# An attention stage on eight cores: units four slots sooner, another order of query tiles, turning behind the projection, a sum that reads PSUM

## The chip, the cores and the metric

One Trainium2 chip, all 8 cores, one launch. Cores 0 to 3 work on the first sequence of the batch, cores 4 to 7 on the second; each core of a die ends with another 128 rows of the output. Nothing is passed between cores: every core computes the first layer for its whole sequence. The metric is the device time in microseconds of the slowest core, from the start to the end of the kernel.

## The reference

Two decoder layers, each an attention, a second mixing step and a feed-forward part, each with a residual sum and a normalisation. The diff touches the first attention alone (the rest is left out here):

```python
qkv = jnp.einsum('btc,oc->bto', x, w_attn)            # T = 512, C = 1024, 32 heads of 32
q, k, v = jnp.split(qkv, 3, axis=-1)
q, k = _apply_rope(q, cos, sin), _apply_rope(k, cos, sin)
scores = jnp.einsum('bhqd,bhkd->bhqk', q, k) / jnp.sqrt(hd)
attn = jax.nn.softmax(jnp.where(causal, scores, -jnp.inf), axis=-1)
y = jnp.einsum('bhqk,bhkd->bhqd', attn, v)
# prefix: 10 adapter rows through the same w_attn give ak, av
ascores = gating[0] * jax.nn.softmax(jnp.einsum('bhqd,xhkd->bhqk', q, ak) / jnp.sqrt(C), axis=-1)
y = y + jnp.einsum('bhqk,xhkd->bhqd', ascores, av)
return jnp.einsum('btc,oc->bto', y, w_proj)           # then x = layernorm(x + this)
```

Products are made to nearly 32-bit accuracy with 16-bit operands: each operand is split into a high half and the rest (the low half), and three products are summed.

## The kernel before

The program runs three stages one behind the other: `stage_attention0`, `stage_dense`, `stage_layer1`, with a barrier of all engines between them. Inside a stage each engine has its own list of instructions, written out by hand, and semaphores order them; an engine works through its list strictly in order.

**Slots.** The first stage is laid out over slots `s` from 0 to SLOTS - 1. The heads come in NG = 8 groups of G = 4 heads. A group of slots, a round, has ROUND = 16 slots, one for each of the 4 x 4 pairs of a head and a query tile of 128 rows. Round `lg` projects q, k and v of group `lg` (`project`, L268 to L292): in each slot six of the 24 products of a 128-row tile, so tile t of the sequence is projected in the slots 4t to 4t + 3 of its round. The projections of all groups fill the slots 0 to 127. Behind them lies what this document calls the tail: only attention is left, with the column sums (`context_sums`, L372) and the first steps of the output projection (`project_out`, L384) at fixed slots from 132 and from 140 on.

**Units and windows.** A unit `u` is one head and one query tile; four units (four heads) of the same tile are a window `w`. Unit `u` starts in slot START + u, and its parts follow with fixed distances: scores in pairs in the even slots on TensorE (`scores`, L319), the biased maximum on VectorE (`biased_scores`, L519, the instruction of L524), two exponentials on ScalarE one slot later (L483 writes the high half, L484 the full value in PSUM), the low half on VectorE two slots later (`split_lo`, L70), the turning DMA of both halves on SyncE's queue three slots later (`turn_probs`, L219, L224), and the product with v on TensorE seven slots later (`attend`, L336). A query tile t needs 128(t + 1) keys, so the tiles differ in length by up to four times. ORDER says which tile comes in which window of a group; it was (3, 0, 2, 1).

Scores need the turned q and k of their group. `turn_qk` (L308) turns tiles 0 and 1 in slot 10 of the round and tiles 2 and 3 in slot 2 of the next one; GpSimd rotates q and k before (`rope`, L661), ScalarE writes the high half (`qk_hi`, L453), VectorE the low half (`qk_lo`, L565), in the slot behind. The projections of tiles 1 and 3 and `turn_qk` share one PSUM bank, so the projection that starts in slot 12 of a round waits for that low half too.

**Finished windows.** Three windows' distance behind, a window is finished: `prefix_attend` (L395) adds the prefix's part in PSUM, VectorE normalises (`normalise`, L527 to L540), TensorE turns the result (`turn_y`, L401), and ScalarE and VectorE write its halves into yT (L500, L630), which the output projection reads. `attend` of a window waits for the low half of the window two before it, as they share a bank.

**Others in the same slots.** From round 1 on GpSimd splits the next group's weights (`weights`, L648 and L650, both in SBUF) and issues their loads. In the slots of PREP_AT ScalarE and VectorE prepare pieces of the context and of the output projection's weights (`piece`; VectorE's split of a projection piece is an L70 whose inputs and output are all in SBUF). SyncE's list has, slot by slot, the turn of a unit, the load of a piece, and in slot ROUND * NG the four loads of x (L258), 512 KB each.

Of the kernel before, what the change touches and what calls it, by code (L numbers as in the profile page):

```python
# [16 lines left out]
F32 = mybir.dt.float32  # L17
# [3 lines left out]
ALU = mybir.AluOpType  # L21
# [3 lines left out]
P = 128  # L25
# [7 lines left out]
G = 4  # L33
NG = NH // G
# [44 lines left out]
def stage_attention0(nc, m, d):  # L79
    with ExitStack() as ctx:  # L80
# [3 lines left out]
        WK = KT // 4  # L84
        ROUND = G * TT
        UNITS, WINS = NG * ROUND, NG * TT
        START = ROUND + G
        SLOTS = START + UNITS + 3 * G
        ORDER = (3, 0, 2, 1)
        EXP, LOW, TURN, ATTEND = 1, 2, 3, 7  # L90

        LIN, SC, OB = m.ps[0:2], m.ps[2:6], m.ps[6:8]
# [21 lines left out]
        tot, rc = sb("tot", [P, 2 * TT, 2, G], F32), sb("rc", [P, 2, 2, G], F32)  # L114
        anm, ab, aprobs = sb("anm", [P, TT * G], F32), sb("ab", [P, TT, GP], F32), sb("aprobs", [P, TT, GP], F32)
        apT_h, apT_l = sb("apT_h", [GP, 2, TT, P], F16), sb("apT_l", [GP, 2, TT, P], F16)
        y, ya = sb("y", [P, 2, P], F32), sb("ya", [P, P], F32)

        STAGING = 2
        p_st = (m.xo[:, :], m.xoT[:, :, :].rearrange("p k t -> p (k t)"))  # L120
# [48 lines left out]
        PRODUCTS = 3 * KT  # L169
        SHARE = PRODUCTS // G  # L170
        PS_AT, PT_AT = G, G + 2
        PREFIX_AT = (12, 14)
        AVT = slice(2 * P, 3 * P)
        QK_AT = (10, ROUND + 2)

# [33 lines left out]
        with nc.Block() as block:  # L209
            @block.sync  # L210
            def _(sp):
# [37 lines left out]
                for s in range(SLOTS):  # L249
                    if (u := unit(s, TURN)) is not None:  # L250
                        turn_probs(u)
                    ago = s - LOADS
                    if ago in PREP_AT and PREP_AT[ago] + STAGING < PIECES:
                        load_piece(PREP_AT[ago] + STAGING)
                    if s == ROUND * NG:
                        sp.wait_ge(w_lo, 4 * (NG - 2))
                        for t in range(TT):
                            sp.dma_start(m.x[:, t, :], d["x"][t * P:(t + 1) * P, :]).then_inc(x_in, 16)  # L258
# [3 lines left out]
            def _(pe):  # L262
# [56 lines left out]
                def scores(u):  # L319

                    w, n = u // G, key_len(u)
                    g = w // TT
                    q = slice(tile_of(w) * P, (tile_of(w) + 1) * P)
                    if u % ROUND == 0:
                        pe.wait_ge(qkt_lo, 2 * (g + 1))
                    wait(pe, exp_lo, u - 2)
                    for p in range(3):
                        for j in (u % G, u % G + 1):
                            rows = slice(j * HD, (j + 1) * HD)
                            mm = pe.matmul(SC[j][:, 0:n], (qkT_l if p == 2 else qkT_h)[rows, g % 2, 0, q],  # L330
                                           (qkT_l if p == 1 else qkT_h)[rows, g % 2, 1, 0:n],
                                           start=(p == 0), stop=(p == 2), tile_position=(j * HD, 0))
                            if p == 2:
                                mm.then_inc(s_ready, 1)
# [60 lines left out]
                def prefix_attend(w):  # L395
                    g = w // TT
                    pe.wait_ge(at_lo, g + 1)
                    three(OB[w % 2][:, YP], apT_h[:, g % 2, w % TT, :], apT_l[:, g % 2, w % TT, :], avz_h[:, g % 2, :], avz_l[:, g % 2, :],
                          True, True).then_inc(ap_done, 1)
# [5 lines left out]
                for s in range(SLOTS):  # L405
                    j, at, lg = s % G, s % ROUND, lg_of(s)
                    if j % 2 == 0 and (u := unit(s, 0)) is not None:
                        scores(u)
                    if (u := unit(s, ATTEND)) is not None:
                        attend(u)  # L410
                    if j == 0 and (w := window(s, 2)) is not None:
                        prefix_attend(w)
                    if j == 0 and (w := window(s, 3)) is not None:
                        turn_y(w)
                    if lg is not None:
                        project(lg, s % ROUND // G, j * SHARE, (j + 1) * SHARE)
                        if at in PREFIX_AT:
                            project_prefix(lg, PREFIX_AT.index(at))
                    for part in qk_part(s):
                        if s == QK_AT[0]:  # L420
                            pe.wait_ge(const_in, 16 * 7)
                        turn_qk(*part)
                    if s in COLS_AT:
                        context_sums(COLS_AT[s])
                    if s in PROJ_AT:
                        project_out(PROJ_AT[s])
                    if (g := attending(s, PS_AT)) is not None:
                        prefix_scores(g)
                    if (g := attending(s, PT_AT)) is not None:
                        turn_prefix_probs(g)  # L430
# [81 lines left out]
            def _(dve):  # L512
# [14 lines left out]
                def normalise(w):  # L527
# [6 lines left out]
                    wait(dve, yt_ready, w - 1)  # L534
                    dve.reciprocal(rc[:, i, :, :], tot[:, w % (2 * TT), :, :]).then_inc(o_step, 1)
                    dve.wait_ge(o_step, base + 1)
                    dve.tensor_tensor(four(y[:, i, :]), four(OB[i][:, Y]), over(0), ALU.mult).then_inc(o_step, 1)
                    dve.tensor_tensor(four(ya[:, :]), four(OB[i][:, YP]), over(1), ALU.mult).then_inc(o_step, 1)
                    dve.wait_ge(o_step, base + 3)
                    dve.tensor_tensor(y[:, i, :], y[:, i, :], ya[:, :], ALU.add).then_inc(y_done, 1)  # L540

                def prefix_softmax(g):
                    dve.wait_ge(as_ready, g + 1)
# [1358 lines left out]
```

## Time and profile before

| what | value |
|---|---|
| median of the runs | 630.48 us (3 runs, 625.42 to 634.51) |
| profiled execution, its own time | 629.83 us |
| its span, first to last instruction, slowest core (2) | 628.0 us |
| spans of the eight cores | 616.8 to 628.0 us |
| TensorE busy | 526.1 us, 84% |
| VectorE busy | 445.1 us, 71% |
| ScalarE busy | 339.1 us, 54% |
| GpSimd busy | 286.0 us, 46% |
| granted TensorE clock, mean of core 2 | 0.907 |

A profile is of one execution, on the slowest core. A row of a view names a line of the kernel, the engine (PE is TensorE, DVE VectorE, ACT ScalarE, POOL GpSimd, SP SyncE; PEld is TensorE's loading of weights), the operation, what it writes and reads, the shape and the count; in brackets is how long the engine stood before it and what ended that. Matmuls are pipelined and their ends are modelled. The granted clock is a share of full speed, 1.00 being 2.4 GHz and 0.50 being 1.2 GHz. All rows are of core 2.

### The profile page before, as it was taken

Reading aid. Unit: us, or ns where it says so; the run is one execution under the profiler, and the core shown is the slowest. Engines: PE = TensorE matmul, PEld = TensorE weight load, DVE = VectorE, ACT = ScalarE, POOL = GpSimd, SP = SyncE. Lnnn points to the kernel's source line nnn. Section 1 sums busy time; section 2 is a strip of 40 time slices with the busy share of each in tenths; the row PEclk is TensorE's granted clock in tenths of the full one; section 3 lists DMA queues with packets and bytes.
Section 4 is the critical chain, followed back from the end, with each engine's and each line's share of the span. In section 5 each row is a group of like instructions: output and inputs, shape, how many; then the busy total and the mean of one; then the engine's idle time right before and its main releaser. Section 6 shows DMA issues by size and latency. Waiting matters only on the chain. (4 is left out here: it accounts for less than half of the span.)

```text
span 628.0 us, 12999 instructions; the slowest of 8 cores (616.8 to 628.0 us)
## 1 busy us (share of the span) xinstructions
PE 526.1 (84%) x4748; PEld 314.9 (50%) x4748; DVE 445.1 (71%) x1079; ACT 339.1 (54%) x794; POOL 286.0 (46%) x340
## 2 busy tenths in 40 slices
PE   3759999999999999979699799999888797898542
PEld 1434555555555555534335345554786574894220
DVE  3657878888888788765536987788538696875664
ACT  4537776867787777645226223212239793756030
POOL 0585958685868563400029751133327660305220
PEclk9996989998999899967878799999987899779965
DMA  8756978889888645494443360000099913449200
GB/s 231 236 176 128 201 133 175 159 177 141 178 154 181 123 73 100 85 209 80 72 191 117 118 256 14 1 1 2 8 321 325 285 71 118 170 184 215 53 1 33
DMA packets 101552, 86.29 MB, mean 137 GB/s; under 512 B 90096, under 2 KB 91504, under 8 KB 99952
## 3 DMA queue, kind: packets, MB, share of 16 engines
q1 hardware_dynamic: 99024, 72.60, 45.9%
q0 software_dynamic: 2464, 12.85, 8.2%
q8 instruction: 38, 0.62, 0.4%
q14 instruction: 26, 0.21, 0.1%
HBM read 66.29 MB, written 0.52 MB: 106 GB/s over the span
## 5 line engine op out<-in xcount | busy, mean ns | idle before, releaser
L289 PE MATMUL bank<-a_w_h,xT 128*128 128x384 f16 x512 | 150.7, 341 | 13.8 <-DVE a_w_l L70 9.7
L483 ACT ACTIVATE a_probs<-bank,a_nmax 128x512 f16<-128x512 f32 (+3 forms) x128 | 67.8, 530 | 65.6 <-DVE a_nmax L524 58.8
L524 DVE CUSTOM_DVE_ANT_0 bank<-bank,a_bias 128x512 f32<-128x512 f32 (+3 forms) x128 | 60.5, 510 | 39.6 <-PE bank L330 29.9
L289 PE MATMUL bank<-a_w_l,xT 128*128 128x384 f16 x256 | 87.6, 342 | 0.0
L289 PEld LDWEIGHTS bank<-a_w_h,xT 128*128 128x128 f16 x512 | 51.7, 101 | 48.4 <-DVE a_w_l L70 11.7
L484 ACT ACTIVATE bank<-bank,a_nmax 128x512 f32<-128x512 f32 (+3 forms) x128 | 64.5, 504 | 0.0
L70 DVE SCALAR_TENSOR_TENSOR a_probs<-bank,a_probs 128x512 f16<-128x512 f32 (+3 forms) x128 | 60.8, 480 | 4.1 <-ACT bank L484 4.1
L668 POOL TENSOR_TENSOR a_t<-a_qk,a_cos 128x256 f32<-128x256 f32 x32 | 24.4, 762 | 71.9 <-ACT a_qk L448 52.7
L264 PE MATMUL bank<-a_v_h,a_probsT 128*128 128x32 f16 x320 | 38.2, 181 | 5.3 <-DMA a_probsT<-a_probs 3.3
L857 PE MATMUL bank<-s,yT_h 128*128 128x512 f16 x100 | 35.9, 446 | 6.6 <-DVE de_sums L1099 4.2
L650 POOL TENSOR_TENSOR a_w_l<-x,a_w_h 128x768 f16<-128x768 f32 x24 | 40.1, 1669 | 2.0
L264 PEld LDWEIGHTS bank<-a_v_h,a_probsT 128*128 128x128 f16 x320 | 27.3, 97 | 26.1 <-issue 15.1
L857 PE MATMUL bank<-de_w_h,xT 128*128 128x512 f16 x128 | 39.4, 379 | 0.0
L265 PE MATMUL bank<-a_v_l,a_probsT 128*128 128x32 f16 x320 | 36.9, 177 | 0.0
L266 PE MATMUL bank<-a_v_h,a_probsT 128*128 128x32 f16 x320 | 36.9, 177 | 0.0
L753 POOL TENSOR_TENSOR de_rstd<-de_ve,de_half 128x1 f32<-128x1 f32 x12 | 6.6, 552 | 64.8 <-DVE de_ve L734 64.8
L672 POOL TENSOR_TENSOR a_t<-a_qk,a_sin 128x128 f32<-128x128 f32 x64 | 32.1, 522 | 0.0
L330 PE MATMUL bank<-a_qkT_h 32*128 32x512 f16 (+3 forms) x128 | 20.2, 312 | 13.1 <-DVE a_qkT_l L70 9.7
L289 PEld LDWEIGHTS bank<-a_w_l,xT 128*128 128x128 f16 x256 | 25.5, 100 | 10.0 <-issue 1.5
L442 ACT ACTIVATE a_w_h<-x 128x768 f16<-128x768 f32 x32 | 26.9, 845 | 3.7 <-DMA x<-in_w_attn 3.7
L648 POOL TENSOR_SCALAR x<-x 128x768 f32<-128x768 f32 x24 | 25.1, 1048 | 7.3 <-ACT a_w_h L442 7.2
L265 PEld LDWEIGHTS bank<-a_v_l,a_probsT 128*128 128x128 f16 x320 | 27.3, 97 | 1.5 <-issue 0.3
(313 smaller groups left out, 1509.4 us busy)
## 6 DMA issues: line engine op xcount, KB each, us to landing
x<-in_w_attn POOLq DMA_DIRECT2D x24, 384.0 KB, 4.7
de_p_st<-in_w_base SPq DMA_DIRECT2D x8, 512.0 KB, 4.8
s<-in_w_q SPq DMA_DIRECT2D x1, 4096.0 KB, 13.8
l_s<-in_w_xq SPq DMA_DIRECT2D x4, 1024.0 KB, 10.4
l_s<-in_w_o SPq DMA_DIRECT2D x1, 4096.0 KB, 16.3
s<-in_w_xk SPq DMA_DIRECT2D x1, 4096.0 KB, 26.9
l_s<-in_ctxT SPq DMA_DIRECT2D x1, 4096.0 KB, 13.8
x<-in_w_attn SPq DMA_DIRECT2D x8, 384.0 KB, 7.4
```

Source lines behind the costliest of these rows:

```text
L70: return eng.scalar_tensor_tensor(out=out, in0=src, scalar=scale, in1=hi, op0=ALU.mult, op1=ALU.subtract)
L264: pe.matmul(out, lh, rh, start=start, stop=False)
L265: pe.matmul(out, lh, rl, start=False, stop=False)
L266: return pe.matmul(out, ll, rh, start=False, stop=stop)
L289: mm = pe.matmul(LIN[i % 2][:, 0:QKV], m.xT[:, i, k, int(p == 2), :], (w_l if p == 1 else w_h)[:, lg % 2, k, :], start=(n == 0), stop=(n = ...
L442: act.activation(w_h[:, lg % 2, at, :], w_st[:, at, :], ACT.Copy, scale=WS).then_inc(w_hi, 1)
L483: act.activation(probs[:, u % RING, 0:n], SC[u % 4][:, 0:n], ACT.Exp, bias=shift, scale=-1.0).then_inc(exp_hi, 1)
L484: act.activation(SC[u % 4][:, 0:n], SC[u % 4][:, 0:n], ACT.Exp, bias=shift, scale=-1.0, accum_out=tot[:, w % (2 * TT), 0, u % G:u % G + 1] ...
L524: dve.tensor_tensor_reduce(SC[u % 4][:, 0:n], SC[u % 4][:, 0:n], bias[:, T - n:T], -1.0, BIG, ALU.add, ALU.min, nmax[:, u % RING:u % RING ...
L650: pool.tensor_tensor(w_l[:, lg % 2, at, :], w_st[:, at, :], w_h[:, lg % 2, at, :], ALU.subtract).then_inc(w_lo, 1)
L672: pool.tensor_tensor(o2[:, :, :, z * h:(z + 1) * h], src[:, :, :, (1 - z) * h:(2 - z) * h], sn, ALU.mult).then_inc(rope_part, 1)
L857: mm = pe.matmul(bank(n, h)[:, :], lhs(k, int(z == 2)), (rhs_l if z == 1 else rhs_h)[:, k, halves(h)], start=(i == 0), stop=(last and i == ...
```

## The change

- START is ROUND and no longer ROUND + G: every unit comes four slots sooner, and SLOTS is four less. The column sums, the steps of the output projection, the prefix's scores and the turning of q and k keep their slots.
- ORDER is (0, 3, 2, 1). Tile 0 comes first and needs only the first half of the turned q and k; a second wait stands ahead of the group's second window.
- Turning a finished window stands behind the slot's projection in TensorE's list, and no longer ahead of it.
- The prefix's first projection moves from slot 12 to slot 13 of a round.
- In `normalise` the first product is written back to PSUM, the second goes to `y`, and the sum reads one input from `y` (SBUF) and one from PSUM. The buffer `ya` is gone.
- The loads of x stand three slots sooner in SyncE's list.

```diff
--- before.py
+++ after.py
@@ -84,9 +84,9 @@
         WK = KT // 4
         ROUND = G * TT
         UNITS, WINS = NG * ROUND, NG * TT
-        START = ROUND + G
+        START = ROUND
         SLOTS = START + UNITS + 3 * G
-        ORDER = (3, 0, 2, 1)
+        ORDER = (0, 3, 2, 1)
         EXP, LOW, TURN, ATTEND = 1, 2, 3, 7
 
         LIN, SC, OB = m.ps[0:2], m.ps[2:6], m.ps[6:8]
@@ -114,7 +114,7 @@
         tot, rc = sb("tot", [P, 2 * TT, 2, G], F32), sb("rc", [P, 2, 2, G], F32)
         anm, ab, aprobs = sb("anm", [P, TT * G], F32), sb("ab", [P, TT, GP], F32), sb("aprobs", [P, TT, GP], F32)
         apT_h, apT_l = sb("apT_h", [GP, 2, TT, P], F16), sb("apT_l", [GP, 2, TT, P], F16)
-        y, ya = sb("y", [P, 2, P], F32), sb("ya", [P, P], F32)
+        y = sb("y", [P, 2, P], F32)
 
         STAGING = 2
         p_st = (m.xo[:, :], m.xoT[:, :, :].rearrange("p k t -> p (k t)"))
@@ -169,7 +169,7 @@
         PRODUCTS = 3 * KT
         SHARE = PRODUCTS // G
         PS_AT, PT_AT = G, G + 2
-        PREFIX_AT = (12, 14)
+        PREFIX_AT = (13, 14)
         AVT = slice(2 * P, 3 * P)
         QK_AT = (10, ROUND + 2)
 
@@ -252,7 +252,7 @@
                     ago = s - LOADS
                     if ago in PREP_AT and PREP_AT[ago] + STAGING < PIECES:
                         load_piece(PREP_AT[ago] + STAGING)
-                    if s == ROUND * NG:
+                    if s == ROUND * NG - 3:
                         sp.wait_ge(w_lo, 4 * (NG - 2))
                         for t in range(TT):
                             sp.dma_start(m.x[:, t, :], d["x"][t * P:(t + 1) * P, :]).then_inc(x_in, 16)
@@ -322,6 +322,8 @@
                     g = w // TT
                     q = slice(tile_of(w) * P, (tile_of(w) + 1) * P)
                     if u % ROUND == 0:
+                        pe.wait_ge(qkt_lo, 2 * g + 1)
+                    if u % ROUND == G:
                         pe.wait_ge(qkt_lo, 2 * (g + 1))
                     wait(pe, exp_lo, u - 2)
                     for p in range(3):
@@ -410,10 +412,11 @@
                         attend(u)
                     if j == 0 and (w := window(s, 2)) is not None:
                         prefix_attend(w)
+                    if lg is not None:
+                        project(lg, s % ROUND // G, j * SHARE, (j + 1) * SHARE)
                     if j == 0 and (w := window(s, 3)) is not None:
                         turn_y(w)
                     if lg is not None:
-                        project(lg, s % ROUND // G, j * SHARE, (j + 1) * SHARE)
                         if at in PREFIX_AT:
                             project_prefix(lg, PREFIX_AT.index(at))
                     for part in qk_part(s):
@@ -534,10 +537,10 @@
                     wait(dve, yt_ready, w - 1)
                     dve.reciprocal(rc[:, i, :, :], tot[:, w % (2 * TT), :, :]).then_inc(o_step, 1)
                     dve.wait_ge(o_step, base + 1)
-                    dve.tensor_tensor(four(y[:, i, :]), four(OB[i][:, Y]), over(0), ALU.mult).then_inc(o_step, 1)
-                    dve.tensor_tensor(four(ya[:, :]), four(OB[i][:, YP]), over(1), ALU.mult).then_inc(o_step, 1)
+                    dve.tensor_tensor(four(OB[i][:, Y]), four(OB[i][:, Y]), over(0), ALU.mult).then_inc(o_step, 1)
+                    dve.tensor_tensor(four(y[:, i, :]), four(OB[i][:, YP]), over(1), ALU.mult).then_inc(o_step, 1)
                     dve.wait_ge(o_step, base + 3)
-                    dve.tensor_tensor(y[:, i, :], y[:, i, :], ya[:, :], ALU.add).then_inc(y_done, 1)
+                    dve.tensor_tensor(y[:, i, :], y[:, i, :], OB[i][:, Y], ALU.add).then_inc(y_done, 1)
 
                 def prefix_softmax(g):
                     dve.wait_ge(as_ready, g + 1)
```

## Rows read from the trace of the kernel before

**Rows 1.** Windows: length, busy (count) of PE, PEld, DVE, ACT, POOL, clock, DMA.
```profile
170.59:202.43 31.84, 29.14 (x339) 17.05 (x339) 27.03 (x84) 24.49 (x70) 23.01 (x33) 1.00 0.86 176
235.64:263.84 28.20, 27.71 (x327) 16.59 (x328) 22.35 (x80) 19.15 (x61) 9.97 (x20) 1.00 0.53 95
263.84:314.88 51.04, 37.27 (x357) 19.02 (x358) 29.59 (x108) 23.87 (x77) 3.16 (x9) 0.79 0.57 116
```

**Rows 2.** Tile y: count, duration ns least/median/longest, first and last start.
```profile
L537 DVE TENSOR_TENSOR a_y<-bank,a_rc x32: 290/291/292, 71.6 to 311.2; 128x128 f32<-128x128 f32 x32
L540 DVE TENSOR_TENSOR a_y<-a_y,a_ya x32: 291/292/1696, 72.1 to 311.7; 128x128 f32<-128x128 f32 x32
```

**Rows 3.** Timeline of VectorE in the round of 137 us: start, length, what.
```profile
158.02 1.22 DVE L70 SCALAR_TENSOR_TENSOR s<-xo,s 128x1024 f16<-128x1024 f32 x1
...
160.10 1.70 DVE L540 TENSOR_TENSOR a_y<-a_y,a_ya 128x128 f32<-128x128 f32 x1
```

**Rows 4.** Timeline of GpSimd in the same stretch.
```profile
158.05 1.88 POOL L648 TENSOR_SCALAR x<-x 128x768 f32<-128x768 f32 x1
160.01 1.64 POOL L650 TENSOR_TENSOR a_w_l<-x,a_w_h 128x768 f16<-128x768 f32 x1
```

**Rows 5.** Timeline of TensorE, rounds of 170 and 235 us; in brackets its wait.
```profile
177.18 0.39 PE L330 MATMUL bank<-a_qkT_h 32*128 32x512 f16 x2 [1.17 <-DVE a_qkT_l L70]
...
193.69 0.33 PE L403 MATMUL bank<-ident,a_y 128*128 128x128 f32 x1 [0.52 <-DVE a_y L540]
194.29 0.34 PE L289 MATMUL bank<-a_w_h,xT 128*128 128x384 f16 x1 [0.27 <-DVE a_qkT_l L70]
...
241.44 0.39 PE L330 MATMUL bank<-a_qkT_h 32*128 32x512 f16 x2 [0.38 <-DVE a_qkT_l L70]
```

**Rows 6.** Timeline of ScalarE in the tail, its first exponential of tile 3.
```profile
277.15 0.69 ACT L483 ACTIVATE a_probs<-bank,a_nmax 128x512 f16<-128x512 f32 x1 [6.77 <-DMA a_probsT<-a_probs]
```

**Rows 7.** Timeline of SyncE's queue: its turn in slot 125, and the loads of x.
```profile
257.54 1.20 SPq L224 DMA_TRANSPOSE a_probsT<-a_probs  x1
...
264.26 2.90 SPq L258 DMA_DIRECT2D x<-in_x  x4
```

**Rows 8.** Groups by line and shape, up to 320 us: busy us, mean ns, idle before.
```profile
L70 DVE SCALAR_TENSOR_TENSOR a_probs<-bank,a_probs 128x384 f16<-128x384 f32 x32 | 17.6, 549 | 3.0 <-ACT bank L484 3.0
L524 DVE CUSTOM_DVE_ANT_0 bank<-bank,a_bias 128x384 f32<-128x384 f32 x32 | 17.2, 578 | 15.9 <-ACT bank L484 8.2 <-PE bank L330 7.5
...
L70 DVE SCALAR_TENSOR_TENSOR a_probs<-bank,a_probs 128x128 f16<-128x128 f32 x32 | 8.9, 278 | 0.0
L524 DVE CUSTOM_DVE_ANT_0 bank<-bank,a_bias 128x128 f32<-128x128 f32 x32 | 8.8, 301 | 5.3 <-PE bank L330 5.0 <-issue 0.3
```

**Rows 9.** Timeline of TensorE in slot 18, where it turns q and k.
```profile
42.25 0.66 PE L316 MATMUL bank<-ident,a_r 128*128 128x128 f32 x4 [3.46 <-POOL a_r L676]
```

**Rows 10.** Timeline of TensorE in the tail: turning, first products of pairs, column sum.
```profile
267.45 0.66 PE L316 MATMUL bank<-ident,a_r 128*128 128x128 f32 x4 [0.75 <-POOL a_r L676]
...
269.70 0.60 PE L330 MATMUL bank<-a_qkT_h 32*128 32x512 f16 x2 [1.38 <-DVE a_qkT_l L70]
...
277.43 0.39 PE L330 MATMUL bank<-a_qkT_h 32*128 32x512 f16 x2
...
281.34 0.29 PE L330 MATMUL bank<-a_qkT_h 32*128 32x128 f16 x2
...
283.19 3.41 PE L380 MATMUL bank<-qb,ones 128*128 128x512 bf16 x8 [0.24 <-DVE a_apT_l L70]
...
288.80 0.34 PE L330 MATMUL bank<-a_qkT_h 32*128 32x384 f16 x2
...
298.48 0.28 PE L330 MATMUL bank<-a_qkT_h 32*128 32x256 f16 x2
...
302.28 0.28 PE L330 MATMUL bank<-a_qkT_h 32*128 32x256 f16 x2
```

**Rows 11.** Line L224 from 100 to 235 us: the turning DMAs, issue to landing.
```profile
DMA to landing us min/median/max: 2.3/3.7/7.0
```

## The prediction

> **What bounds the kernel now.** I read the windows of the slowest core first, then the waits of TensorE inside them, then the engine that ended each wait, and last the DMAs of the end of the stage. All that the diff touches lies in the first stage. It projects and attends from 7 to 264 us, and from 264 us it only attends: its tail. In a round (16 slots, one group of four heads) TensorE is the bound: a round of 31.84 us has 29.14 us of it, so 2.70 us are idle. In the last round, of 28.20 us, 0.49 us are idle [rows 1]. What the last round lacks is GpSimd's split of the next weights (L648, L650). The reader is to see the connection in VectorE's sum of a finished tile, L540. Both its inputs are in SBUF; its median is 292 ns and its longest 1696 ns, while L537 beside it, with one input in PSUM, never leaves 290 to 292 ns [rows 2]. The long one runs from 160.10 to 161.80 us, and GpSimd's L650 from 160.01 to 161.65 us [rows 3, 4]: the sum stands until L650 is through. TensorE meets this twice a round: ahead of tile 3's scores it waits 1.17 us for the low half of the turned q and k, which VectorE makes behind L540 (0.38 us in the last round), and eight slots later 0.52 us ahead of turning the finished tile and 0.27 us ahead of the projection [rows 5].
>
> The tail takes 51.04 us, TensorE is busy for 37.27 us of it, at a mean granted clock of 0.79 [rows 1]. Here a chain rules: scores, VectorE, ScalarE, the turning DMA, attend. Its hole is ScalarE's wait of 6.77 us until 277.15 us for a turned tile [rows 6], which queued behind the four loads of x that SyncE issued from 264.26 us on [rows 7].
>
> **The addition.** L537 then writes its product back to PSUM and the sum reads it there. No row shows a VectorE operation of this form with an output in PSUM at 128 columns except L524, 301 ns with one input from PSUM and one from SBUF [rows 8]; the nearest otherwise is L537, 291 ns. Bounds: nothing, or 10 ns for each of 64 operations, 0.6 us in all and not on the path; I take nothing. What it gives: 0.79 us ahead of tile 3's scores (1.17 less 0.38) and the 0.52 and 0.27 us eight slots later, 1.58 us a round, in the five rounds (2 to 6) that have both split weights and finished tiles. The most is the whole difference in idle time, 2.70 less 0.49, 2.2 us a round.
>
> The row of L540 (1.70 us beside L650, 0.29 us alone) is what the Trainium skill says (SBUF — State Buffer, Who interferes with whom): a VectorE instruction with two SBUF inputs is shut out while a GpSimd instruction that reads SBUF holds the shared port, and the other way round. Against the change stands VectorE: DVE Perf Modes, the section on the TRN2 errata, with 62 cycles more for a PSUM source than for an SBUF one; by that estimate 32 sums would cost about 2 us more of VectorE. The rows of L537 (291 ns, PSUM) and of a free L540 (291 ns, SBUF) show no such difference, so the measurement decides.
>
> **The order of tiles.** A round's slots now hold tile 0, 3, 2, 1 and no longer 1, 3, 0, 2: the two longest stand side by side. Tile 3 keeps its slots. In the eight slots behind it VectorE has four biased maxima of 384 keys in place of 128, 4 x (578 - 301) = 1.11 us, and by the slot in which the next tile's scores wait for it two low halves, 2 x (549 - 278) = 0.54 us [rows 8]: it comes 1.65 us later to the low half of q and k on which the projection waits. Of this 1.41 us were L540's stretch, which is gone; 0.24 us remain. It also comes later to the split of a projection piece (L70, at 158.02 us), which has two SBUF inputs; before, that started 0.03 us ahead of L648 and GpSimd stood instead, 1.88 us [rows 3, 4]. Started later it can meet L650 in flight: 0 to 1.64 us. Behind it are queued the low half of a unit (next scores), the normalising and the low half of q and k (next projection). By my walk the split arrives within a few tenths of L650's start, so it meets it in some rounds; since the light tiles 1 and 0 follow and let VectorE catch up, I put 0.24 us on every round and about as much for the collisions. A round then gains 1.58 - 0.48 = 1.1 us, five rounds 5.5 us. Bounds: 5 x 2.2 = 11 us gained, and 5 x (1.58 - 0.24 - 1.64), 1.5 us lost. Turning a finished tile behind the projection and the prefix's projection one slot later cost nothing: the same instructions in the same engine, and ScalarE comes to the turned tile only in the next slot; their worth is in the waits counted already.
>
> **The start.** Four units of 128 keys now run in slots 16 to 19. TensorE waits there 3.46 us for GpSimd's rotation [rows 9], which covers their scores. VectorE's work on them, 4 x (0.301 + 0.278) = 2.3 us [rows 8], falls mostly into the same wait. I take +0.5 us, bounds 0 and +2.3 us.
>
> **The tail.** SyncE's order now has the loads of x three slots sooner. In slot 125 it issued a turn at 257.54 us, lasting 1.20 us, so x starts at 258.7 us in place of 264.26 [rows 7], 5.5 us sooner. Before, the turns queued behind x were through 12.9 us after x's first issue (277.15 less 264.26) [rows 6, 7], so now at 271.6 us. The first of them is unit 107, and TensorE attends to it in slot 130, ahead of turning q and k. That turning stood at 267.45 us and led to tile 3's first scores at 269.70 us [rows 10]; it is 4.2 us late. Tile 3's second pair moves with it, from 277.43 to 281.6 us. The next tile's first scores come 3.91 us after that (281.34 less 277.43), at 285.5 us; they are now tile 2's, which stood at 288.80 us: 3.3 us gained. From there to tile 1's second pair it was 13.48 us, with six steps of the output projection in it, two of which with their slots take 3.80 us (298.48 to 302.28) [rows 10], about 1.45 us for a step alone as an estimate. Now the second column sum (3.41 us [rows 10]) and two steps lie there: 3.41 - 4 x 1.45 = -2.4 us, 11.1 us, so 296.6 us, 5.7 us sooner than 302.28. From those scores to the next stage's first product, with which the window of the tail ends, it was 12.60 us (314.88 less 302.28) [rows 1, 10]. Five steps in place of one now lie in it, 5.8 us more of TensorE, mostly under the chain through the turning DMA; I take 1.7 us on the path. Tail: -4.0 us. Bounds: if x does not hold up unit 107, 4.2 us more, -8.2 us; if all the 5.8 us of steps stay on the path, +0.1 us, and another 2 us if tile 3's and tile 2's work on VectorE doesn't fit under the column sum.
>
> **Sum.** +0.5 - 5.5 - 4.0 = -9.0 us. The profiled execution took 629.83 us (span 628.0 and 1.8 around it), so 620.8 us; it stands 0.65 us under the median of 630.48. The later stages do not change and move as a block.
>
> **The rivals.** Full gain: the split never meets L650 and x holds nothing up. Then +0.5 - 5 x 2.0 - 8.2 us: about 612 us. For it: before, the split of a piece got through at 1.22 us [rows 3]; against it: the long distance of x to its turns.
>
> The stall moves: the split of the piece meets L650 in every round, which takes back 1.64 of 1.58 us, and the tail's steps stay on the path. Start +0.5, rounds 0 to +1.5, tail -4.0 to +0.1: 626 to 632 us. For it: both instructions are of the kind that blocked L540 and L648. By the Trainium skill's rule above (SBUF — State Buffer, Who interferes with whom) whichever starts first holds the port, so the collision is decided by a few tenths of a microsecond.
>
> The turning DMAs come late: slower than before. Tile 3's four transposes are now followed by tile 2's, in the slots of the weight loads. A turn is issued four slots ahead of its use, 4 x 31.84 / 16 = 8.0 us; in the rounds the longest took 7.0 us, the median 3.7 us [rows 11], and nobody waited. From 8.0 us on TensorE waits in order with the projection behind it; 3 us once a round in seven rounds are 21 us, 620.8 + 21 = 642 us. Against it: the bytes of a round stay the same.
>
> **Chances.** Forecast, 614 to 626 us: 0.52. Full gain: 0.20. The stall moves: 0.21. Late turns: 0.07. The range of 611 to 630 us leaves out the outer half of the second, a part of the third and the last, 2 in 10. Two per cent, about what a measurement of this kernel can tell from none, is 12.6 us: faster takes the full gain and the lower edge of the forecast (0.08), 0.28; slower by over 2% is most of the late turns, 0.05; within it 0.67.
>
> **What would show it.** L540 at 0.29 us in all 32, and TensorE's wait ahead of tile 3's scores near 0.4 us in every round: the addition. A split of a piece of 1.5 to 2.8 us in rounds 3 to 6, with a TensorE wait behind it: the collision. Rounds 2 to 6 near 30.7 us. In the tail: the first turn behind x landing near 272 us on the old clock, q and k turned right behind it, and 47 us from the last projection to the next stage. The prediction is wrong if the rounds don't shorten, if turns take over 8 us in the rounds, or if the tail shrinks by over 8 us.

## The result, and the profile after

The kernel after takes 631.72 us (median of 20 runs), the kernel before beside it 630.2 us; the ratio is 1.0057, with a 95% interval of 1.0034 to 1.0079. The change makes the kernel half a per cent slower. 620.8 us were predicted, with a range up to 630: the time lies outside it, and it moved the other way. All rows of after are of core 6, the slowest (span 634.5 us, its own time 636.29 us). The profiled executions of experiments 4 and 9 below fell in a slower state, so their stages are means of cores 4 to 7 alone. In the file after, lines behind `scores` stand two to three further down: the sum is L543, GpSimd's two passes are L651 and L653, a piece's two passes L579 and L581.

First the windows of two full rounds, 3 and 5, of the last round and of the tail, beside [rows 1]:

```profile
111.19:144.58 33.39, 30.22 (x338) 17.84 (x338) 26.15 (x84) 24.80 (x70) 21.91 (x32) 0.95 0.92 165
176.21:207.60 31.39, 28.82 (x337) 17.25 (x338) 26.04 (x84) 24.81 (x70) 21.92 (x32) 1.00 0.84 166
240.45:269.11 28.66, 27.87 (x324) 16.71 (x324) 22.96 (x82) 19.33 (x62) 10.25 (x22) 1.00 0.64 103
269.11:316.28 47.17, 35.02 (x324) 17.85 (x324) 24.44 (x88) 20.51 (x62) 2.88 (x8) 0.76 0.52 104
```

The tail is 3.87 us shorter (51.04 to 47.17), the last round 0.46 us longer, and a full round at a granted clock of 1.00 only 0.45 us shorter (31.84 to 31.39) where 1.1 us were predicted. The other round, 33.39 us, has a mean granted clock of 0.95: inside it the clock fell to 0.50 for a while. Over the eight cores that happened in 11 of the 40 rounds 2 to 6 before and in 22 of them after, in all eight in round 2; such a round is 1.2 to 2.4 us longer than the same round of that kernel on a core at full clock. Where the addition's gain went is seen in a round. The tile y, beside [rows 2]:

```profile
L543 DVE TENSOR_TENSOR a_y<-a_y,bank x32: 286/286/289, 67.5 to 313.2; 128x128 f32<-128x128 f32 x32
```

The tile that holds the output projection's weights, in whose low half the split of a piece is written (same columns):

```profile
L70 DVE SCALAR_TENSOR_TENSOR s<-xo,s x4: 2459/2460/2464, 131.6 to 227.3; 128x1024 f16<-128x1024 f32 x4
```

The timeline of VectorE, where a piece of round 1 and one of round 5 are prepared, beside [rows 3]:

```profile
64.37 2.01 DVE L581 TENSOR_SCALAR qb<-xo 128x1024 bf16<-128x1024 f32 x1
...
195.90 2.46 DVE L70 SCALAR_TENSOR_TENSOR s<-xo,s 128x1024 f16<-128x1024 f32 x1
198.29 0.54 DVE L70 SCALAR_TENSOR_TENSOR a_probs<-bank,a_probs 128x384 f16<-128x384 f32 x1
...
199.49 0.29 DVE L543 TENSOR_TENSOR a_y<-a_y,bank 128x128 f32<-128x128 f32 x1
199.70 0.68 DVE L70 SCALAR_TENSOR_TENSOR a_qkT_l<-bank,a_qkT_h 128x512 f16<-128x512 f32 x1
```

The timeline of GpSimd in the same two places, beside [rows 4]:

```profile
63.87 1.96 POOL L653 TENSOR_TENSOR a_w_l<-x,a_w_h 128x768 f16<-128x768 f32 x1
...
194.72 0.83 POOL L651 TENSOR_SCALAR x<-x 128x768 f32<-128x768 f32 x1
195.64 1.64 POOL L653 TENSOR_TENSOR a_w_l<-x,a_w_h 128x768 f16<-128x768 f32 x1
```

SyncE's queue, the loads of x, beside [rows 7]:

```profile
264.01 2.65 SPq L258 DMA_DIRECT2D x<-in_x  x4
```

And the timeline of TensorE, rounds 1 and 5 and then the tail, beside [rows 5, 10]:

```profile
66.91 0.28 PE L332 MATMUL bank<-a_qkT_h 32*128 32x256 f16 x2 [1.68 <-DVE a_probs L70]
...
182.10 0.39 PE L332 MATMUL bank<-a_qkT_h 32*128 32x512 f16 x2 [0.29 <-DVE a_qkT_l L70]
...
198.89 0.28 PE L332 MATMUL bank<-a_qkT_h 32*128 32x256 f16 x2 [1.40 <-DVE a_probs L70]
...
200.44 0.34 PE L289 MATMUL bank<-a_w_h,xT 128*128 128x384 f16 x1 [0.39 <-DVE a_qkT_l L70]
...
274.47 0.21 PE L264 MATMUL bank<-a_v_h,a_probsT 128*128 128x32 f16 x1 [3.39 <-DMA a_probsT<-a_probs]
...
274.73 1.09 PE L316 MATMUL bank<-ident,a_r 128*128 128x128 f32 x4
...
277.24 0.61 PE L332 MATMUL bank<-a_qkT_h 32*128 32x512 f16 x2 [0.54 <-DVE a_qkT_l L70]
...
287.88 0.50 PE L332 MATMUL bank<-a_qkT_h 32*128 32x384 f16 x2 [0.34 <-DVE a_probs L70]
...
302.31 0.28 PE L332 MATMUL bank<-a_qkT_h 32*128 32x256 f16 x2
```

The addition did what it was to do: the sum is never longer than 289 ns, and the wait ahead of tile 3's scores fell from 1.17 to 0.29 us. But the split of a piece, 1.22 us before [rows 3], takes 2.46 us: it starts 0.26 us behind GpSimd's L653 and stands until that is through at 197.28 us. Behind it in VectorE's list are the low half of a unit, for which the next scores wait 1.40 us, and the low half of q and k, for which the projection waits another 0.39 us. All this falls into slot 12 of the round. It is so in each of the rounds 3 to 6, on core 6 (four splits of 2459 to 2464 ns) and on the others (all 32 take 2454 to 2486 ns). In rounds 1 and 2 a pass of a context piece (L581 in round 1, L579 in round 2, each with one input, in SBUF) stands in the same way, with waits of 1.68 us and, at 100.74 us, of 2.10 us behind it. Behind that last wait, from 102.76 us on, the granted clock of core 6 fell to 0.50.

### The profile page after: what moved, and what is told of

It is laid out like the page before. It is cut to its first block and busy times, and to the rows that moved or that the text cites. A ratio compares the mean times of both kernels' runs of the same rounds, so it can differ in the third digit from the quotient of the medians.

```text
span 634.5 us, 13007 instructions; the slowest of 8 cores (615.5 to 634.5 us)
## 1 busy us (share of the span) xinstructions
PE 525.0 (83%) x4748; PEld 315.5 (50%) x4748; DVE 444.6 (70%) x1079; ACT 341.0 (54%) x794; POOL 279.5 (44%) x340
## 3 DMA queue, kind: packets, MB, share of 16 engines
q0 software_dynamic: 2464, 12.85, 8.2%
## 5 line engine op out<-in xcount | busy, mean ns | idle before, releaser
L289 PE MATMUL bank<-a_w_h,xT 128*128 128x384 f16 x512 | 152.7, 344 | 14.3 <-DVE a_w_l L70 8.7
L486 ACT ACTIVATE a_probs<-bank,a_nmax 128x128 f16<-128x128 f32 (+3 forms) x128 | 68.0, 531 | 53.9 <-DVE a_nmax L527 49.8
L527 DVE CUSTOM_DVE_ANT_0 bank<-bank,a_bias 128x128 f32<-128x128 f32 (+3 forms) x128 | 60.5, 509 | 41.9 <-PE bank L332 37.0
L487 ACT ACTIVATE bank<-bank,a_nmax 128x128 f32<-128x128 f32 (+3 forms) x128 | 64.7, 505 | 0.0
L70 DVE SCALAR_TENSOR_TENSOR a_probs<-bank,a_probs 128x128 f16<-128x128 f32 (+3 forms) x128 | 61.2, 481 | 4.5 <-ACT bank L487 3.8
L653 POOL TENSOR_TENSOR a_w_l<-x,a_w_h 128x768 f16<-128x768 f32 x24 | 39.7, 1656 | 2.0
L860 PE MATMUL bank<-s,yT_h 128*128 128x512 f16 x100 | 32.7, 412 | 5.8 <-DVE de_sums L1102 3.5
L332 PE MATMUL bank<-a_qkT_h 32*128 32x128 f16 (+3 forms) x128 | 20.6, 318 | 15.5 <-DVE a_probs L70 10.0
L289 PEld LDWEIGHTS bank<-a_w_l,xT 128*128 128x128 f16 x256 | 25.7, 101 | 10.5 <-issue 2.2
L675 POOL TENSOR_TENSOR a_t<-a_qk,a_sin 128x128 f32<-128x128 f32 x64 | 30.6, 499 | 0.0
L70 DVE SCALAR_TENSOR_TENSOR l_pT_l<-bank,l_pT_h 128x512 f16<-128x512 f32 x32 | 22.0, 689 | 8.4 <-ACT l_pT_h L1500 8.0
```

The source lines that it names most:

```text
L70: return eng.scalar_tensor_tensor(out=out, in0=src, scalar=scale, in1=hi, op0=ALU.mult, op1=ALU.subtract)
L289: mm = pe.matmul(LIN[i % 2][:, 0:QKV], m.xT[:, i, k, int(p == 2), :], (w_l if p == 1 else w_h)[:, lg % 2, k, :], start=(n == 0), stop=(n = ...
L486: act.activation(probs[:, u % RING, 0:n], SC[u % 4][:, 0:n], ACT.Exp, bias=shift, scale=-1.0).then_inc(exp_hi, 1)
L487: act.activation(SC[u % 4][:, 0:n], SC[u % 4][:, 0:n], ACT.Exp, bias=shift, scale=-1.0, accum_out=tot[:, w % (2 * TT), 0, u % G:u % G + 1] ...
L527: dve.tensor_tensor_reduce(SC[u % 4][:, 0:n], SC[u % 4][:, 0:n], bias[:, T - n:T], -1.0, BIG, ALU.add, ALU.min, nmax[:, u % RING:u % RING ...
L653: pool.tensor_tensor(w_l[:, lg % 2, at, :], w_st[:, at, :], w_h[:, lg % 2, at, :], ALU.subtract).then_inc(w_lo, 1)
```

## The experiments

**Theory.** The addition is worth its 1.6 us a round; the new order brings VectorE 1.2 us later to the piece, into GpSimd's subtraction in flight, and that gives the gain back. **Rivals:** VectorE has too much to do behind two long tiles, whoever else is at work; or the PSUM form of the sum, the order of turns, or the loads of x take the time.

The traces' stages, as means over the cores: the time between the first projection products of successive rounds, from the last projection to the next stage's first product (tail), and that product's start. A star marks the mean of cores 4 to 7; the others are of all eight. Over all eight the next stage starts at 308.09 us in experiment 4 and at 296.95 us in experiment 9. The means hold the rounds with a fallen clock too.

| kernel | rounds 0, 1 | round 2 | rounds 3 to 6 | round 7 | tail | next stage at | ratio to before (95%) |
|---|---|---|---|---|---|---|---|
| before | 66.06 | 31.97 | 129.15 | 28.19 | 49.83 | 312.51 | 1 |
| after | 69.30 | 33.80 | 128.55 | 28.66 | 46.59 | 314.54 | 1.0057 (1.0034 to 1.0079) |
| 1 addition alone | 66.05 | 30.81 | 119.01 | 28.14 | 50.30 | 301.66 | 0.9858 (0.9802 to 0.9913) |
| 2 no addition | 69.81 | 35.98 | 141.24 | 28.66 | 48.03 | 331.10 | 1.0313 (1.0260 to 1.0366) |
| 3 pieces late | 65.01 | 30.64 | 120.62 | 29.11 | 47.14 | 299.89 | 0.9829 (0.9784 to 0.9874) |
| 4 weights early * | 67.02 | 30.60 | 123.66 | 28.66 | 47.90 | 305.00 | 0.9874 (0.9810 to 0.9939) |
| 5 light tile behind | 68.92 | 33.12 | 121.66 | 28.42 | 45.80 | 305.19 | 0.9851 (0.9795 to 0.9907) |
| 6 before, pieces late | 66.73 | 31.98 | 127.93 | 28.97 | 49.95 | 312.86 | 0.9977 (0.9907 to 1.0046) |
| 7 turns first | 68.57 | 33.51 | 129.28 | 28.59 | 47.27 | 314.52 | 1.0010 (0.9980 to 1.0040) |
| 8 x late | 70.50 | 33.80 | 129.06 | 28.66 | 44.65 | 313.64 | 0.9985 (0.9949 to 1.0020) |
| 9 pieces late, x spread * | 67.54 | 30.27 | 120.24 | 29.10 | 43.45 | 297.81 | 0.9729 (0.9681 to 0.9777) |
| 10 addition, x spread | 65.43 | 30.81 | 119.08 | 28.13 | 50.25 | 301.13 | 0.9861 (0.9802 to 0.9921) |

**1. The addition alone**, on the kernel before:

```diff
-                    dve.tensor_tensor(four(y[:, i, :]), four(OB[i][:, Y]), over(0), ALU.mult).then_inc(o_step, 1)
-                    dve.tensor_tensor(four(ya[:, :]), four(OB[i][:, YP]), over(1), ALU.mult).then_inc(o_step, 1)
+                    dve.tensor_tensor(four(OB[i][:, Y]), four(OB[i][:, Y]), over(0), ALU.mult).then_inc(o_step, 1)
+                    dve.tensor_tensor(four(y[:, i, :]), four(OB[i][:, YP]), over(1), ALU.mult).then_inc(o_step, 1)
...
-                    dve.tensor_tensor(y[:, i, :], y[:, i, :], ya[:, :], ALU.add).then_inc(y_done, 1)
+                    dve.tensor_tensor(y[:, i, :], y[:, i, :], OB[i][:, Y], ALU.add).then_inc(y_done, 1)
```

> The kernel before with one edit: the sum of a finished tile reads one product from PSUM; order, start, x loads as before. If the addition is worth what the prediction says (1.58 us in each of rounds 2 to 6), the time falls by about 8 us, to 622 to 624 us, the sum stays at 0.29 us in all 32 tiles, and TensorE's wait ahead of tile 3's scores falls from 1.17 to about 0.4 us. Rival 1, the stall only moves to the split of a projection piece even with the old order, since VectorE reaches that split 1.4 us earlier: 628 to 631 us, with splits of 1.7 to 2.9 us. Rival 2, the PSUM form of the sum is itself dear: 631 to 634 us.

620.21 us, ratio 0.9858: 8.9 us gained (0.0142 of 628.9). The sum is 286 to 289 ns in all 32 tiles, the longest split of a piece 1.25 us, and the wait ahead of tile 3's scores 0.39 us. A round of 31.84 us becomes one of 29.64 us, both at a granted clock of 1.00:

```profile
167.96:197.60 29.64, 28.80 (x338) 17.03 (x338) 24.87 (x84) 24.45 (x70) 23.99 (x33) 1.00 0.87 183
```

TensorE's longest wait in the rounds 3 to 6 is 0.40 us here, and the clock fell in none of them, on no core. The addition is worth somewhat more than was predicted, and with the old order the split of the piece stays ahead of GpSimd. Both rivals of the expectation fall.

**2. The kernel after without the addition** (the reverse of the diff above).

> The kernel after with the sum of a finished tile back on two SBUF operands; order, start, x loads as after. If the addition gains 0.8 to 1.6 us a round and the new order loses it through the split of a piece that meets GpSimd's subtraction, both stalls stand together here: 636 to 642 us, with a sum of up to 1.7 us in the slot behind tile 3 and a split of a piece of 1.2 to 2.5 us. Rival, the two stalls share one cover (only one of them can meet the same GpSimd instruction): 631 to 633 us, the sum long and the split short or the other way round.

647.49 us, ratio 1.0313: above the theory's own range. Order, start, turning and x without the addition cost 18.6 us (647.49 less 628.9), so the addition is worth more in the new order than in the old; part of that is the granted clock, which fell in all 40 of the rounds 2 to 6 here. Both stalls stand one behind the other, against two GpSimd instructions. VectorE:

```profile
202.33 2.47 DVE L70 SCALAR_TENSOR_TENSOR s<-xo,s 128x1024 f16<-128x1024 f32 x1
...
205.93 1.60 DVE L543 TENSOR_TENSOR a_y<-a_y,a_ya 128x128 f32<-128x128 f32 x1
```

GpSimd in the same stretch:

```profile
202.08 1.65 POOL L653 TENSOR_TENSOR a_w_l<-x,a_w_h 128x768 f16<-128x768 f32 x1
...
205.75 1.64 POOL L653 TENSOR_TENSOR a_w_l<-x,a_w_h 128x768 f16<-128x768 f32 x1
```

**3. The pieces later**, on the kernel after: VectorE's side of the meeting is moved.

```diff
-            {ROUND * (1 + n // 2) + (9, 13)[n % 2]: n + AT_FIRST for n in range(PIECES - AT_FIRST)}
+            {ROUND * (1 + n // 2) + (13, 14)[n % 2]: n + AT_FIRST for n in range(PIECES - AT_FIRST)}
```

> The kernel after with each round's first piece prepared four slots later (ScalarE in slot 13, VectorE in slot 14, the second in 14 and 15), among the light tiles, where GpSimd idles 3.8 us in the round. If the collision of that piece with GpSimd's subtraction is what took the gain (waits of 1.40 and 0.39 us in slot 12 of rounds 3 to 6, 1.68 and 2.10 us in rounds 1 and 2), the time falls by 4 x 1.5 + 2 x 1.5 us = 9 us, to 621 to 625 us; slot 12 falls from 4.10 us to 2.5 us, all splits of pieces stay near 1.22 us. Rival, VectorE is simply behind after eight units of 512 and 384 keys and would be late without the piece too: 630 to 632 us, slot 12 over 3.5 us.

617.68 us, ratio 0.9829: lower than expected, because rounds 1 and 2 also gain over 3 us each. Slot 12 falls from 4.10 to 2.18 us. With rounds 0 and 1 at 65.01 us the earlier start shows no cost. In the rounds 2 to 6 the clock fell on one core alone. By itself this run does not tell a meeting from a load, as it takes 1.2 us of work out of VectorE's crowded slots. Small meetings are left: the first splits of rounds 3 and 5 take 1.34 to 1.38 us (one 1.72 us), and in the following one GpSimd stands: first VectorE's row, then GpSimd's.

```profile
194.80 1.22 DVE L70 SCALAR_TENSOR_TENSOR s<-xoT,s 128x1024 f16<-128x1024 f32 x1
```

```profile
194.98 1.15 POOL L684 TENSOR_TENSOR a_akz<-a_akv,a_bm 128x40 f32<-128x40 f32 x1 [2.04 <-DVE a_akv L565]
```

**4. The weights earlier**, on the kernel after: GpSimd's side is moved, VectorE's work stays where it is.

```diff
-        W_FIRST, W_AT = (5, 9, 10, 11), (1, 5, 7, 10)
+        W_FIRST, W_AT = (5, 9, 10, 11), (1, 5, 6, 10)
```

> The kernel after with VectorE's work left in place, and the other side of the meeting moved: the third quarter of the next weights is split one slot sooner (ScalarE in slot 6, GpSimd in 7, where it idles 3.6 us). If the meeting with GpSimd is the cause, the split of the piece is 1.2 us again, TensorE's wait of 1.40 us in slot 12 is gone, and the time is 617 to 623 us, as it was with the pieces later. Rival, VectorE has too much in slots 8 to 12, whoever else is at work: slot 12 stays over 3.5 us and the time 629 to 632 us.

623.05 us, ratio 0.9874, at the upper edge of what was expected. VectorE's split in the same slot, then GpSimd's subtraction, now 0.8 us behind its end, then TensorE's wait that is left in slot 12:

```profile
188.77 1.21 DVE L70 SCALAR_TENSOR_TENSOR s<-xo,s 128x1024 f16<-128x1024 f32 x1
```

```profile
190.76 1.64 POOL L653 TENSOR_TENSOR a_w_l<-x,a_w_h 128x768 f16<-128x768 f32 x1
```

```profile
192.07 0.34 PE L289 MATMUL bank<-a_w_h,xT 128*128 128x384 f16 x1 [0.39 <-DVE a_qkT_l L70]
```

This tells them apart. The 1.40 us are gone with VectorE's list unchanged: the meeting is the cause. Slot 12 is 2.85 us where it was 4.10 with the meeting and 2.18 without the piece: of the 1.92 us between the last two, 1.25 are the meeting and 0.67 the piece's place, so the rival of too much work holds for a third. At full clock a whole round is 31.4 us in after, mostly 30.5 us here, 30.1 us in experiment 3 and 29.6 us in experiment 1: of the 1.8 us that after lacks against experiment 1, the meeting is 0.9 us, the piece's place 0.4 us, and 0.5 us are left to the rest of the change. One cost is new here: 27 times in the rounds 2 to 6 of the eight cores TensorE waits for a turning DMA, for 0.2 to 2.7 us, where in after it does so twice (0.60 and 0.74 us). So the third rival of the prediction shows in this run; what made the turns late is not tested.

**5. A light tile behind tile 3**, on the kernel after:

```diff
-        ORDER = (0, 3, 2, 1)
+        ORDER = (0, 3, 1, 2)
```

> The kernel after with tiles 2 and 1 changed about: a round holds tile 0, 3, 1, 2, so that four units of 256 keys and not of 384 stand behind tile 3. VectorE then comes to the split of the round's first piece about 4 x 0.14 = 0.6 us sooner (biased maxima of 0.43 in place of 0.57 us). In the kernel after the split began 0.26 us behind GpSimd's subtraction, so it would now begin some 0.3 us ahead of it, and GpSimd would stand, as in the kernel before. If the meeting is decided by which comes first, the split takes 1.2 to 1.6 us in rounds 3 to 6, TensorE's wait in slot 12 falls under 0.5 us, and the time is 619 to 625 us (the tail ends on a longer tile, up to 2 us more). Rival, any two adjacent tiles of over 128 keys put VectorE behind far enough to be caught: the split stays over 2 us and the time 630 to 634 us.

620.6 us, ratio 0.9851. VectorE, GpSimd and TensorE in the same slots:

```profile
193.54 1.25 DVE L70 SCALAR_TENSOR_TENSOR s<-xo,s 128x1024 f16<-128x1024 f32 x1
```

```profile
193.81 2.49 POOL L653 TENSOR_TENSOR a_w_l<-x,a_w_h 128x768 f16<-128x768 f32 x1
```

```profile
196.74 0.34 PE L289 MATMUL bank<-a_w_h,xT 128*128 128x384 f16 x1 [0.22 <-DVE a_qkT_l L70]
```

The split begins 0.27 us ahead of L653, where it was 0.26 us behind it, and now GpSimd stands for 0.85 us; TensorE's wait in that slot is down to 0.22 us. Half a microsecond of order inside VectorE's list is worth 1.7 us in each of the rounds 3 to 6 ((128.55 - 121.66) / 4). About 0.9 us of that is a round at full clock (31.4 to 30.5 us); the rest is mostly the clock, which fell in 14 of these 32 rounds in after and in none here. The meeting is not wholly gone: the round's second split now takes 1.61 to 1.73 us in rounds 3 to 5, with a wait of up to 0.85 us behind it. In rounds 1 and 2, where a piece has two passes, little changed.

**6. The pieces later in the kernel before** (the diff of experiment 3, nothing else).

> The kernel before with its first piece four slots later and nothing else: neither the addition nor the new order. There the split of the piece came first and GpSimd stood for 1.88 us, and the sum of two SBUF operands met the subtraction behind it. Without the split in its way GpSimd comes to the subtraction about 1 us sooner and VectorE to the sum 1.2 us sooner, so the sum still meets it: 627 to 631 us, the longest sums over 1.2 us. Rival, late pieces are worth their 14 us in any order, and the collision is no part of the change's account: 614 to 620 us.

629.91 us, ratio 0.9977. The longest sum:

```profile
L540 DVE TENSOR_TENSOR a_y<-a_y,a_ya x32: 291/292/1143, 75.5 to 312.4; 128x128 f32<-128x128 f32 x32
```

Late pieces are worth nothing clear of the noise where GpSimd was the one that stood. The sum still meets GpSimd and takes up to 1.14 us on this core, a little under what was expected, and the first split now stands too (1.59 to 1.61 us in rounds 3 to 5, on seven cores in all three).

**7. Turning ahead of the projection**, on the kernel after, with the prefix's projection back:

```diff
+                    if j == 0 and (w := window(s, 3)) is not None:
+                        turn_y(w)
                     if lg is not None:
                         project(lg, s % ROUND // G, j * SHARE, (j + 1) * SHARE)
-                    if j == 0 and (w := window(s, 3)) is not None:
-                        turn_y(w)
...
-        PREFIX_AT = (13, 14)
+        PREFIX_AT = (12, 14)
```

> The kernel after with the finished tile turned ahead of the projection again and the prefix's projection back in slots 12 and 14; the rest as after. The prediction put these two moves at nothing: 630 to 633 us. Rival, with the sum late in slot 12 the turn ahead of the projection makes TensorE wait for it and the projection with it: 634 to 637 us, slot 12 about 0.5 us longer in every round.

629.2 us, ratio 1.0010, just under what was expected; the next stage begins at 314.52 us against 314.54. The two moves together are worth nothing in the stage as a whole, as predicted, though a round at full clock is 31.8 us without them and 31.4 us with them. The rest of the difference from after, whose interval overlaps this one, lies behind the stage, where the programs are alike.

**8. The loads of x later**, on the kernel after:

```diff
-                    if s == ROUND * NG - 3:
+                    if s == ROUND * NG:
```

> The kernel after with the four loads of x back in the slot of before, three slots later; nothing else changed. If the earlier x is what shortened the tail from 49.83 to 46.59 us (mean of the cores), the tail is 49 to 51 us and the time 634 to 636 us. Rival, the new order of tiles shortened the tail and x's place is worth under 1 us: 631 to 632 us with a tail of 46 to 47.5 us.

627.59 us, ratio 0.9985, with a tail of 44.65 us: under both expectations. The earlier x is no help; it costs 1.9 us of tail. In its trace q and k are turned 3.1 us behind the last projection (271.08 us), and not 5.6 us behind it, after a turn that is queued behind x:

```profile
274.14 1.11 PE L316 MATMUL bank<-ident,a_r 128*128 128x128 f32 x4 [0.75 <-POOL a_r L679]
...
276.66 0.61 PE L332 MATMUL bank<-a_qkT_h 32*128 32x512 f16 x2 [1.25 <-DVE a_qkT_l L70]
```

Tile 3's first scores come 5.6 us behind the last projection, in after 8.1 us (277.24 less 269.11).

**9. Pieces late and x spread**, on the kernel after: experiment 3, and one load of x in every fourth slot of the last round.

```diff
-                    if s == ROUND * NG - 3:
+                    if s // ROUND == NG - 1 and s % G == 0:
                         sp.wait_ge(w_lo, 4 * (NG - 2))
-                        for t in range(TT):
+                        for t in (s % ROUND // G,):
```

> The kernel with the pieces four slots later, and the four loads of x issued one at a time ahead of the tail, in slots 0, 4, 8 and 12 of the last round, where no weights or pieces are loaded. If the loads of x in one bunch are what holds the turned tiles up at the head of the tail (with them TensorE waited 3.39 us for unit 107's turn; with x three slots later the tail was 44.65 us against 46.59), the tail falls by 3 to 5 us, to about 43 us, the last round stays under 29.5 us, and the time is 613 to 615 us. Rival, the loads delay the turns of the last round instead: that round over 31 us and the time 617 us or more.

612.5 us, ratio 0.9729: faster than both kernels, with a tail of 43.45 us and a last round of 29.10 us. This is the version to keep.

**10. The old order with the addition and x spread** (the diffs of 1 and 9's x, on the kernel before).

> The kernel before (old order, old start) with the addition from PSUM and x in the same four slots of the last round. It asks what the new order is worth once the pieces and x are out of its way. With the old order the tail was 50.3 us in the kernel with the addition alone, and the rounds 29.66 us against 30.2 us with the new order and late pieces. If the new order's tail is its worth (5 us from the order, 2.5 us given back in the rounds), this one is 2 to 4 us above the same kernel with the new order and late pieces: 615 to 618 us with a tail of 45 to 47 us. Rival, the tail of the old order was long only through x: 611 to 614 us.

619.35 us, ratio 0.9861, with a tail of 50.25 us. It is above both expectations: in the old order x is worth nothing at all (50.30 us in experiment 1). So the 6.77 us of [rows 6] were a hole in ScalarE off the path: here it waits 1.61 us ahead of that exponential, and the tail is as long. The gain of the tail, 50.25 less 43.45, 6.8 us, belongs to the earlier start and the new order together, which no run separates; they cost 0.3 us a round (120.24 against 119.08 over four).

## Why the prediction was wrong

**The addition: right in place, undersized.** L543 is at 0.29 us in all 32, the wait ahead of tile 3's scores at 0.29 us (0.4 predicted). Alone it gave 2.2 us a round at full clock (31.84 to 29.64), which the text named as the most, where it took 1.58 (experiment 1). The estimate by the Trainium skill (VectorE: DVE Perf Modes, the section on the TRN2 errata), 2 us more for 32 sums from PSUM, does not show: 286 ns at the median against 292 [rows 2].

**The order of tiles: the step that failed.** The text had the mechanism, "Started later it can meet L650 in flight: 0 to 1.64 us", and took 0.24 us a round for it, since "it meets it in some rounds". Two things were wrong in that. The engines' lists repeat from round to round, and the meeting came in all 32 of the rounds 3 to 6 of the eight cores, in experiments 1 and 4 in none; an average between the two is a value that no round took. And "Of this 1.41 us were L540's stretch, which is gone; 0.24 us remain" is a credit for what stands behind the sum. The split stands ahead of it in VectorE's list, so nothing is credited there, and the text's own 1.11 us of longer maxima were nearly the whole shift: before, the split began 2.30 us behind the start of GpSimd's rotation (158.02 less 155.72), after, 3.50 us (195.90 less 192.40). L653 starts 3.24 us behind it. The meeting measured 1.24 us of stretch and 1.79 us of waits (1.40 and 0.39), and without it (experiment 4) a round at full clock is 0.9 us shorter. The Trainium skill's rule in SBUF — State Buffer, Who interferes with whom, agrees with the rows of experiment 5: whichever of the two starts first goes through, and the other stands.

**The granted clock: a term that the sum did not have.** In after the clock fell to 0.50 in 11 more of the 40 rounds than before. At 1.2 to 2.4 us each that is 1.7 to 3.3 us a core, an estimate; the stage lost 2.0 us (312.51 to 314.54). The kernels in which TensorE's longest wait in every round 2 to 6 is 1.0 to 2.1 us (before, after and experiments 2, 6, 7 and 8) are those in which the clock falls in 11 to 40 of the 40 rounds; experiments 1 and 10, with a longest wait of 0.8 us, have no fall, and the seven of experiment 5 all stand in round 2, behind a wait of 1.4 us. That the waits bring the clock down is not tested by itself.

**Rounds 1 and 2: not in the sum as they came.** Round 1 stood in no term for the rounds and round 2 with a gain of 1.1 us, as the prediction looked for the meeting from round 3 on, where pieces are split with L70. But a context piece's passes with a single SBUF input (L579, L581) stand as well: round 1 is 3.07 us and round 2 1.83 us longer in after; in round 2 the clock fell on all eight cores, where before it fell on one. Rounds 2 to 6 together came to +1.2 us (162.35 against 161.12) where -5.5 were predicted.

**The start: not told apart from nothing.** With the pieces out of the way, rounds 0 and 1 take 65.01 us (experiment 3) or 67.54 us (experiment 9, the same start) against 66.06, and single cores lie between 61.2 and 66.9 us in experiment 3, between 63.4 and 68.4 us before. The 0.5 us predicted can neither be shown nor excluded.

**The tail: the sum right, its parts not.** On core 6 it is 3.87 us shorter and over the cores 3.24, where 4.0 were predicted. Counted from the last projection, q and k were turned at 5.6 us (predicted 7.8), tile 3's first scores came at 8.1 us (10.1), tile 2's at 18.8 us (21.7), and tile 1's second pair at 33.2 us (32.8). The loads of x held the first turn up for 10.5 us from their issue at 264.01 us and not for 12.9 us, and the stretch behind tile 2's first scores took 14.4 us and not 11.1. The two errors cancel, so that the sum came out was luck. That x would cost and not help was right; without it the tail is 44.65 us, 5.2 us under before, inside the bound of 8.2.

**The rivals.** The second, the stall that moves, is what happened, in the place named and in every round. Its 626 to 632 us hold the median by luck, because it set 1.64 us a round against 1.58 and gave the tail away; the real balance was rounds 3 to 6 at -0.6 us, rounds 1 and 2 at +4.9, the tail at -3.2. Late turning DMAs hardly showed in after, twice in the rounds 1 to 7 of eight cores and for at most 0.74 us; they did in experiment 4. The full gain fell with the meeting.

## What to carry to other kernels

Where two engines with strictly ordered lists meet at a shared resource, work out which comes first in the steady round and by how much: here all 32 rounds had the same outcome, and not an average of two. When an edit shifts an engine's list, go through every instruction of it in order, and credit a stall that is gone only to what stands behind it. A piece of work with slack belongs in the slots where the other engine is idle: here that was worth 2.3% (1.0057 to 0.9829), and nothing clear of the noise in the kernel before. Read the granted clock of each round before the whole of a difference is put down to a wait.

## What the runs showed that was not expected

- An instruction with a single SBUF input is caught too: VectorE's L581, 0.83 us at its shortest from the same tile, took 2.01 us beside L653. There L653 took 1.96 us in place of 1.64, as it had itself begun inside VectorE's L579 (63.57 to 64.34 us). The Trainium skill (SBUF — State Buffer, Who interferes with whom) has `tensor_scalar` among the operations that can take the shared pair. This trace agrees: in round 2 L579 takes 1.94 us behind L653, and 0.77 us alone. For the meeting the prediction looked only at VectorE's instructions with two inputs.
- A short instruction waits as long as a long one: GpSimd's L684 with 40 columns took 1.15 us behind a split (experiment 3), and 0.24 us alone.
- In the old order, four loads of 512 KB at the head of the tail cost nothing, and in the new order, three slots sooner, 1.9 us: what they delay decides, not how long they take.
